# Time steps of a Mamba-2 block projected channels first and transposed back one slot later

**Profiler page.** The page is one execution under the profiler, slowest core; times in us unless marked ns, Lnnn a source line. Parts: engine busy times, 40 slices in busy tenths (PEclk is TensorE's granted clock), DMA queues, the critical chain, the costliest instruction groups (busy, mean ns, idle before and its releaser), DMA issues. The chain is left out here.

```text
span 1535.4 us, 30806 instructions
## 1 busy us (share of the span) xinstructions
PE 1395.4 (91%) x10240; PEld 1124.9 (73%) x10240; DVE 1197.0 (78%) x2382; ACT 817.7 (53%) x2063; POOL 944.1 (61%) x699
## 2 busy tenths in 40 slices
PE   5689999999999999999999999999993899999994
PEld 3477777777777777777777777877772788888884
DVE  6888899889879989988998899898881655555552
ACT  5566656655655666566556556666653433333320
POOL 0278669758866876787688578768774033322222
PEclk7799999999999999999999999999997899999997
DMA  6533324323433342243334232433323211111110
GB/s 189 173 102 114 104 87 138 98 91 96 127 90 104 97 138 87 94 133 104 90 103 132 73 114 84 128 100 97 111 83 107 92 33 52 61 55 61 55 35 28
DMA packets 83068, 148.10 MB, mean 96 GB/s; under 512 B 9432, under 2 KB 47064, under 8 KB 82912
## 3 DMA queue, kind: packets, MB, share of 16 engines
q1 hardware_dynamic: 82912, 146.17, 30.6%
HBM read 131.44 MB, written 13.66 MB: 95 GB/s over the span
## 5 line engine op out<-in xcount | busy, mean ns | idle before, releaser
L380 POOL TENSOR_TENSOR dec<-dec,g_s 128x512 f32<-128x512 f32 x256 | 322.4, 1280 | 278.6 <-DVE w_end L784 184.3
L543 ACT ACTIVATE xw<-xdt,w_end 128x64 f32<-128x64 f32 x1024 | 257.7, 336 | 155.9 <-DVE w_end L784 151.3
L781 DVE TENSOR_TENSOR_SCAN dec<-a_bc,inj 128x512 f32<-128x512 f32 x256 | 297.3, 1202 | 19.0 <-issue 6.9
L689 DVE SCALAR_TENSOR_TENSOR xc<-pj,cw,xc 128x509 f32<-128x509 f32 (+2 forms) x384 | 261.9, 736 | 0.0
L917 PE MATMUL pj<-h_hi,w_hi 128*128 128x512 f32 x512 | 225.4, 440 | 17.6 <-DVE xc L689 17.6
L1061 PE MATMUL oa<-w_o,yb 128*128 128x256 f32 x1024 | 232.7, 380 | 0.0
L1061 PEld LDWEIGHTS oa<-w_o,yb 128*128 128x128 f32 x1024 | 192.6, 190 | 27.3 <-issue 0.2
L917 PE MATMUL pj<-h_hi,w_lo 128*128 128x512 f32 x512 | 206.5, 403 | 0.0
L917 PE MATMUL pj<-h_lo,w_hi 128*128 128x512 f32 x512 | 206.1, 403 | 0.0
L395 POOL TENSOR_TENSOR yb<-yb,xc 128x512 f32<-128x512 f32 x128 | 163.5, 1277 | 5.4 <-DVE xc L791 5.4
L405 POOL TENSOR_TENSOR acc<-acc,sq 128x512 f32<-128x512 f32 x120 | 155.0, 1291 | 11.4 <-POOL acc L405 8.0
(11 more groups left out here) (198 smaller groups left out, 2663.6 us busy)
## 6 DMA issues: line engine op xcount, KB each, us to landing
a_bc<-decay_scratch SPq DMA_DIRECT2D x128, 512.0 KB, 3.7
p_bc<-product_scratch SPq DMA_DIRECT2D x128, 256.0 KB, 4.0
dec<-w_in SPq DMA_DIRECT2D x17, 256.0 KB, 3.7
xt<-x SPq DMA_DIRECT2D x8, 512.0 KB, 4.8
h_scratch<-xt SPq DMA_DIRECT2D x8, 512.0 KB, 5.1
o_scratch<-o_acc SPq DMA_DIRECT2D x8, 512.0 KB, 5.4
x<-o_scratch SPq DMA_DIRECT2D x8, 512.0 KB, 3.8
hb<-h_scratch SPq DMA_DIRECT2D x8, 512.0 KB, 4.8
```

What stands on the lines that cost most here:

```text
L380: pool.tensor_tensor(d, d, g_s[:, m.q, :], ALU.mult).then_inc(s["m_done"], 1)
L543: last = act.activation(xw[:, c, h * HD:(h + 1) * HD], xdt[:, m.buf, c, h * HD:(h + 1) * HD], ACT.Copy, scale=w_end[:, m.buf, c, h:h + 1])
L689: dve.scalar_tensor_tensor(dst[:, off:T], bank[0:rows, 0:T - off], cw[0:rows, ch, k:k + 1], dst[:, off:T], ALU.mult, ALU.add).then_inc(ste ...
L781: dve.tensor_tensor_scan(dec[:, m.buf, h, :], a_bc[:, h, :], inj[:, :], 0.0, ALU.mult, ALU.add).then_inc(s["scan_done"], 1)
```

**Starting point.**

| what | value |
|---|---|
| median of three runs | 1535.76 us (1534.26 to 1536.95) |
| the profiled execution | 1537.21 us, its span 1535.4 us |
| mean granted TensorE clock | 0.96 |
| TensorE matmul busy | 1395.4 us (91%) |
| VectorE busy | 1197.0 us (78%) |
| ScalarE busy | 817.7 us (53%) |
| GpSimd busy | 944.1 us (61%) |

**Reference program.**

```python
xz = xn @ in_proj_w.T                       # z (2048), x|B|C (2048+64+64), dt (32 heads)
dt_proj = xz[..., D_INNER + XBC_LEN:]
xc  = silu(causal_conv4(xBC) + conv_b)
dt  = jax.nn.softplus(dt_proj + dt_bias)    # one time step per token and head
A   = -jnp.exp(A_log)
def step(h, inp):
    x_t, dt_t, B_t, C_t = inp
    dA = jnp.exp(A[None, :] * dt_t)         # the decay
    h  = dA * h + dt_t * x_t * B_t
    y  = einsum(h, C_t) + D * x_t
```

**Change tried.** The time steps are projected as one tile of 128 channels (the 32 heads, four times over) by 512 tokens, with six matmuls. ScalarE copies 32 rows of it to SBUF at the start of slot 7 (`take_dt`), and TensorE transposes these back to tokens in four transposes (`transpose_dt`) in slot 7. VectorE's `time_step_input` moves from the end of slot 6 into slot 7, its `time_steps` behind the convolution and the states of slot 7. ScalarE's Exp and Ln move behind the weighing in slot 7, the decays' Exp behind the z tiles. The decays are transposed in slot 0 of the next block, behind its first projection. At the kernel's start the order is changed in the same way.

```diff
+        dt_row = hs[0:HEADS, :, 2 * HEADS:2 * HEADS + CH]
...
-            for n in range(1, 11):
+            for n in range(1, 6):
                 head_weights(n)
...
+            def take_dt(i):
+                act.wait_ge(s["dtp_ready"], i + 1)
+                act.activation(dt_row, misc[0:HEADS, :].rearrange("p (c t) -> p c t", c=NC), ACT.Copy
+                               ).then_inc(s["dtp_taken"], 1)
...
+            take_dt(0)
+            for n in range(6, 11):
+                head_weights(n)
             softplus_parts(0)
             head_weights(11)
             head_weights(12)
...
                 if nxt and at.st == 7:
-                    softplus_parts(at.i + 1)
+                    take_dt(at.i + 1)
...
                     weigh(1)
                     weigh(2)
                     weigh(3)
+                if nxt and at.st == 7:
+                    softplus_parts(at.i + 1)
                 if nxt and at.st == 5:
                     scale_h(at.i + 1)
-                if nxt and at.st == 7:
-                    decay_exp(at.i + 1)
...
                         act.activation(yb[:, at.ring, t, :], pj[t][:, :], ACT.Silu).then_inc(s["z_taken"], 1)
+                if nxt and at.st == 7:
+                    decay_exp(at.i + 1)
...
                 if new and at.st == 0:
                     decays(at.i)
+                if nxt and at.st == 7:
+                    time_step_input(at.i + 1)
...
-                if nxt and at.st == 7:
-                    time_steps(at.i + 1, (at.q + 1) % IPB)
...
                 if mid:
                     chain_states()
+                if nxt and at.st == 7:
+                    time_steps(at.i + 1, (at.q + 1) % IPB)
...
-                if nxt and at.st == 6:
-                    time_step_input(at.i + 1)
...
                 pe.wait_ge(s["hl_done"], 2 * i + 2)
-                cols = slice(P, P + HEADS)
+                project(misc, q, 1).then_inc(s["dtp_ready"], 1)
+
+            def transpose_dt(i):
+                wait_apart(pe, s["dtp_taken"], i + 1)
                 for c in range(NC):
-                    cut = slice(c * CH, (c + 1) * CH)
-                    first = True
-                    for kk in range(KH):
-                        for h, w in ((h_hi, w_hi), (h_hi, w_lo), (h_lo, w_hi)):
-                            last = pe.matmul(misc[:, c * HEADS:(c + 1) * HEADS], h[:, q, kk, cut], w[:, kk, cols],
-                                             start=first, stop=(kk == KH - 1 and h is h_lo))
-                            first = False
+                    last = pe.transpose(misc[:, c * HEADS:(c + 1) * HEADS], dt_row[:, c, :], ident[0:HEADS, 0:HEADS])
                 last.then_inc(s["dtt_ready"], 1)
...
-            for n in range(2):
-                project(pj[n], 0, 2 + n, 2 * KH).then_inc(s["pj_ready"], 1)
+            project(pj[0], 0, 2, 2 * KH).then_inc(s["pj_ready"], 1)
+            transpose_dt(0)
+            project(pj[1], 0, 3, 2 * KH).then_inc(s["pj_ready"], 1)
             transpose_decays(0)
...
                 if mid:
                     tokens(0)
+                if nxt and at.st == 7:
+                    transpose_dt(at.i + 1)
                 if new and not (first_run and k == 0):
                     project_tile(0)
+                if new and at.st == 0 and exists(b, j, SPI):
+                    transpose_decays(at.i)
...
-                if nxt and at.st == 7:
-                    transpose_decays(at.i + 1)
```

More of the change, by code:

```diff
@@ L147, in mamba_phase @@
             "pj_ready x_init conv_step x_ready z_taken bcp_ready bc_init bc_step bc_ready c_moved halo_set "
-            "dtt_ready u_done a_done e_done l_done dtc dt_done da_exp dat_ready dat_taken decay_stored "
+            "dtp_ready dtp_taken dtt_ready u_done a_done e_done l_done dtc dt_done da_exp dat_ready dat_taken decay_stored "
             "a_loaded0 a_loaded1 p_loaded "
```

**Outcome.** New time over old: 0.9915, so faster.

The changed kernel took 1522.05 us (median of four runs, 1520.89 to 1524.76) against 1535.32 us for the kernel before: a ratio of 0.9915, with a 95% interval of 0.9904 to 0.9927. The profiled execution took 1522.76 us, its span 1520.9 us; the mean granted clock was 0.968.

The account below looks back on a forecast made before the run. VectorE and TensorE were taken to hold each other up, VectorE mostly first. Gains of 1.2 and 0.8 us made 2 us for each of seven blocks, 14 us, with the start unchanged: 1522 us, range 1512 to 1531.

Parts of the forecast that it names:

- 2 us gained at each of seven block ends: Net gain per block where slot 0's scans and the outputs behind them come earlier: 1.2 plus 0.8 us, 14 us in all.
- The wait for the projection: VectorE's gap at a block's end, waiting for the small time-step projection: about 3.8 us in each of seven blocks, removed.
- what was given back for it: In slot 7, VectorE's skip then waits about 2 us for TensorE's outputs; another wait of 0.7 us behind Exp and Ln.
- TensorE's 1.3 us per end: At the projection, 24 matmuls of 32 columns take about 2.7 us, six of 512 take 1.4: TensorE gains 1.3 us.
- 0.3 us for four transposes: Taken off TensorE's gain per block: about 0.3 us for four small transposes.
- The step at slot 0's scans: Gain remaining at the next block's slot 0: some 1.2 us where the scans start, another 0.8 us for earlier outputs.
- first term: Some 1.2 us per block remain as gain where slot 0's scans start.
- The second term: Another 0.8 us per block at slot 0, because the outputs behind the scans come earlier.
- The other side: At block boundaries, late Exp, Ln and table loads starve TensorE, clock falls to 0.56: 1 us each, 1543 us; slower 0.07.
- The start: The kernel's start was to be as long as before.

**Why the time came out as forecast, and why the parts did not.**

The forecast was 1522 us, from 2 us gained at each of seven block ends. The kernel took 1522.05 us against 1535.32 us, but the ends gave less by the mechanism that was forecast, the start cost something, and a clock effect that had no term in the sum made up for both. That the times meet to 0.1 us is luck. (A block end is the stretch from slot 6 of one block to slot 2 of the next, some 74 us; the full clock is the upper of TensorE's two levels.)

**Main cause.** At each of seven block ends VectorE no longer waits for the small projection and TensorE has less to do ahead of the outputs that VectorE waits for next; that made the work there 1.3 to 1.9 us shorter at full clock, some 10 us in all. The granted clock no longer falls there, which is worth some 5 us, and 1.2 us were lost at the start. The clock's share is measured: the kernel before with six useless matmuls per block end in TensorE's wait for the convolution, which kept the clock up in the slot behind, took 1530.88 us instead of 1535.74 us. The rest, from 1530.88 to 1522.05 us, is 8.8 us (8.1 us with each time set against the kernel before of its own series). The traces of these two, whose spans are 7.4 us apart, show where it comes from: 73.90 to 72.62 us at ends 1, 3 and 5 (1.28 us each), 74.96 to 73.48 us at ends 2, 4 and 6 (1.48 us each) and 72.91 to 71.03 us at the last (1.88 us), some 10 us, less 1.2 us at the start, 0.6 us between the ends and 1.1 us behind the last one.

Step by step, at ends without a fall in slot 0, the 10 us are: some 5.2 us for VectorE's bias and absolute value, moved behind slot 7's first skip (the product that adds D times x to TensorE's outputs) so that its scans no longer wait for the projection; some 4.5 us for the six wide matmuls in place of the 24 small ones, with the copy and the transposes back paid; and 0.5 us for the chain behind the convolution. The kernel before, the kernel with the first step, the one with the first two and the changed one take 73.90, 73.08, 72.46 and 72.62 us at ends 1, 3 and 5, 74.96, 74.36, 73.70 and 73.48 us at ends 2, 4 and 6, and 72.91, 71.95, 71.32 and 71.03 us at the last. The figures of the kernel before and the 72.46 us are with TensorE's waits filled by matmuls that nobody reads, and the 72.91 us with a fall in slot 7, which in the kernel before cost 0 to 0.3 us at the other ends.

**The wait for the projection** (3.8 us per end, to be removed) went as said, and so did what was given back for it: the first skip now waits 1.86 us where 2 us were expected, the chain 0.78 us for ScalarE's Ln where 0.7 us were expected (1.3 and 0.45 us at ends 1, 3 and 5). But this removal alone is worth little. With only VectorE's input moved behind the first skip (and ScalarE's Exp and Ln with it), the small matmuls and the chain ahead of the convolution as before, an end at full clock was 0.6 to 0.8 us shorter, and the kernel took 1535.24 us, no faster than before: a fall of the clock behind the small matmuls, which VectorE's old wait had covered, then costs 1.6 us, as much as one in slot 0. The tile takes away the falls in slot 7, the later chain those in slot 0.

**TensorE's 1.3 us per end** (24 matmuls of 32 columns against six of 512) is right ahead of the outputs: with the tile projected twice over every end became 1.4 us longer, and the kernel took 1533.18 us. What came with the tile was put too low, at 0.3 us for four transposes and nothing for ScalarE's copy: it costs some 0.7 us. With the small matmuls put back, the kernel took 1528.05 us, and an end at full clock was only 0.6 us longer; ScalarE's second start of the convolution, for one, comes 0.50 us late for VectorE now, a wait that VectorE does not have with the small matmuls.

**The step at slot 0's scans** (1.2 us earlier, and 0.8 us more because the outputs come earlier) was mis-sized in its first term. At the fourth block end, the one that the rows of before showed, measured from slot 6, the scans start 0.4 us earlier (31.45 to 31.08 us), since the waits of 0.50 us for ScalarE and 0.52 us for the chunk states were not in the sum. The second term held: the wait of 0.90 us ahead of slot 0's skip is gone. With 0.4 us less waiting for slot 0's states that end gave 1.7 us, for 2 us expected.

**What the forecast left out** is the clock in slot 0. It saw one block end, where the clock fell behind the small matmuls, and named that fall without a term for it in the sum; VectorE, held up by its wait for the projection, came to the outputs no earlier than TensorE had them, so the fall cost almost nothing (75.24 us with it, 74.97 us without). At three other ends the clock fell in slot 0, behind TensorE's wait of 2.3 to 2.5 us for the convolution, and these ends cost 1.5 and 2.3 us more than at full clock. The change gave 3.0 to 3.5 us there. This paid for the terms above that were too large, and for the start.

**The other side**, that the late Exp and Ln would starve TensorE and make its clock fall, was the wrong way round. TensorE's longest wait at the new block end is 0.96 us; it was the early chain, Exp, Ln and VectorE's steps ahead of the convolution as before, that starved it. With the tile kept and the chain early, the clock fell at three ends behind waits of 1.26 and 1.28 us, and the kernel took 1526.91 us; filled with nine useless matmuls per end it took 1523.32 us at full clock. At full clock an end with the early chain took 0.15 us less or 0.2 to 0.3 us more than with the late one, so the late chain's worth is next to all the clock.

The Trainium skill, on its page "TensorE: Matmul & The Clock Gate", section "A second HAM failure mode: psum-queue depth-cycling", says of one kernel that frequent short idle spells between groups of matmuls made the clock swing between its two levels. The traces agree that short spells can do it: one wait of 2.3 to 2.5 us, or two of 1.3 us, lay ahead of the falls in slot 0. The falls in slot 7 are another case: they came behind 24 small matmuls in which TensorE had been busy all along (2.80 of 2.80 us in the stretch of the profile).

**The start** was to be as long as before and is 1.2 us longer in the two traces; about 1.0 us of it is the tile's, since VectorE's second copy of the products' ends comes at 78.6 to 79.1 us in the four kernels with small matmuls and at 79.7 to 80.0 us in the four with the tile. ScalarE's copy stands between its head weights, and VectorE, which splits these, waits for them (timelines of ScalarE and VectorE in the changed kernel):

```profile
31.18 0.59 ACT L494 ACTIVATE hs<-misc 32x512 f32<-32x512 f32 x1 [6.82 <-PE misc L928]
...
37.95 1.68 DVE L648 SCALAR_TENSOR_TENSOR w_lo<-dec,ln_c,w_hi 128x256 fp32r<-128x256 f32 x4 [0.83 <-ACT w_hi L452]
```

VectorE's waits for head weights up to 62 us are 4.6 us instead of 3.3 us.

What stays open: how many ends lose the clock differs from one execution to the next, and the traces show one execution each. At the block ends, falls in slot 7 were seen only with the small matmuls, falls in slot 0 only with the early chain. Why the clock falls at one end and not at the next of the same kind is not shown: with only VectorE's input moved, TensorE waited 1.04 and 1.51 us in slot 7 at three ends, and one of them lost the clock.

**What to carry to other kernels.**

Price a wait of the engine that looks slowest by what it would wait for next: taking away VectorE's wait of 3.8 us gave 0.6 to 0.8 us at full clock until TensorE, the engine it waited for next, had less to do as well. Look at the granted clock at every repetition of a stage, not at one, and mark which falls lie under another wait and which end it. Where a short wait of TensorE is followed by a lower clock, move other engines' work out of that wait, or try it with matmuls that nobody reads: where added work makes the kernel faster, the trace shows the clock full again, and the repetitions that had kept it do not change, the clock was the cost.

**What the runs showed of the hardware.**

The clock fell to the lower level behind two waits of TensorE as short as 1.26 and 1.28 us whose ends lay 2.4 us apart, at three block ends, but not at another with waits of 1.26 and 1.26 us. It fell behind 24 matmuls of 32 columns that kept TensorE busy for 2.7 us, at four block ends of seven, and behind twelve of 512 columns over 2.8 us at none of seven. Sixty-three added matmuls of 512 columns made one kernel 3.1 to 3.6 us faster, forty-two another 4.9 us. A matmul of 32 columns takes its turn every 0.11 us, one of 512 columns every 0.23 us (from the timelines of the two projections): a sixteenth of the columns is about half of the time.
